# ScalarE's order in a fused four-stage kernel: 8-bit copies ahead of two norms, and the attention's last norms moved into the last stage

## The diff under test

In stage B, the two norms that ScalarE took right behind a block's last gate copy and square (`g16`, `sq`) now come behind the two 8-bit copies of the next block. The other two keep their place behind the last `u16`. In stage C, the last block's four norms get a job of their own, `("norms", 7)`; the plan puts it behind stage D's job `("x", 2, 3)`, so ScalarE takes them after `hh` of block 1, the four `xh` of block 2 and stage D's norms of block 0, and before `hn` of block 2. VectorE's, GpSimd's and TensorE's orders stay as they are.

```diff
             if kind == "x":
                 act_order.append(("x8", *name[1:]))
+                if name[2] == 1:
+                    act_order += norms[:2]
+                    norms = norms[2:]
             elif kind == "g":
                 act_order += [("g16", *name[1:]), ("sq", *name[1:])]
-                if name[1:] != (NB - 1, pairs - 1):
-                    act_order += norms[:2]
-                    norms = norms[2:]
...
-    order += [("L", NB - 1)] + [("y", NB - 1, c) for c in range(CH)]
+    order += [("L", NB - 1)] + [("y", NB - 1, c) for c in range(CH)] + [("norms", NB - 1)]
...
-    for n, name in enumerate(order):
+    pe_order = order[:-1]
+    for name in order:
...
-        counts.append((name, (n + 1, len(act_order), len(dve_order), len(pool_order))))
-    dve_order += [x for steps, _ in later for x in steps]
-    act_order += [x for _, steps in later for x in steps]
-    counts[-1] = (name, (len(order), len(act_order), len(dve_order), len(pool_order)))
+        elif kind == "norms":
+            act_order += [x for _, steps in later for x in steps]
+        if name == pe_order[-1]:
+            dve_order += [x for steps, _ in later for x in steps]
+        counts.append((name, (len(pe_order) if kind == "norms" else pe_order.index(name) + 1, len(act_order), len(dve_order), len(pool_order))))
...
-        plan += part("C", ("L", last), ("y", last, 1)) + part("D", ("h", 1), ("rr", 0, 1)) + part("C", ("y", last, 1), None)
-        plan += part("D", ("rr", 0, 1), None)
+        plan += part("C", ("L", last), ("y", last, 1)) + part("D", ("h", 1), ("rr", 0, 1)) + part("C", ("y", last, 1), ("y", last, CH - 1))
+        plan += part("D", ("rr", 0, 1), ("x", 2, DC - 1)) + [("C", ("norms", last))] + part("D", ("x", 2, DC - 1), None)
```

More of the change, by code:

```diff
@@ L1158, in stage_c @@
     L = Steps(s.sem("c_pool"), pool_order, 0)
-    M = Steps(s.sem("c_pe"), order, 0)
+    M = Steps(s.sem("c_pe"), pe_order, 0)
     reader = {"mx": (V, "mx"), "mb": (A, "mb"), "s": (V, "sub"), "pv": (V, "ol"), "L": (V, "rl"), "y": (V, "y"), "bias": (V, "bias")}
@@ L1162, in stage_c @@
     n_s = n_m = 0
-    for name in order:
+    for name in pe_order:
         kind, i = name[0], name[1]
@@ L1380, in tensor_engine @@
             last.then_inc(*M.done(*name))
-    return dict(order=order, pe=order, act=act_order, dve=dve_order, pool=pool_order, cuts=cuts_of(counts), banks=banks, uses=uses, free=free,
+    return dict(order=order, pe=pe_order, act=act_order, dve=dve_order, pool=pool_order, cuts=cuts_of(counts), banks=banks, uses=uses, free=free,
                 M=M, A=A, V=V, L=L, sync=sync_engine, gpsimd=pool_engine, vector=vector_engine, scalar=scalar_engine, tensor=tensor_engine,
```

## The program it belongs to

```python
x = _layernorm(x + linear_attention(x))    # stage A: 16 heads, chunks of 64
x = _layernorm(x + gated_ffn_fp8(x))       # stage B: gelu(x8 @ Wg0) * (x8 @ Wg1), cast to 8 bits, @ Wl
x = _layernorm(x + causal_attention(x))    # stage C: one head of 128, softmax over 4096 keys
x = _layernorm(x + moe_low_rank(x))        # stage D: x @ W_base + shared + top-2 of 6 rank-16 experts
```

## Where the time went without the edit

| what | value |
|---|---|
| time, median of 3 runs | 1512.45 us (1510.84 to 1513.06) |
| the profiled execution's own time, and its span | 1513.4 us, 1511.7 us |
| TensorE (PE) busy | 1460.7 us, 97% |
| VectorE (DVE) busy | 1007.6 us, 67% |
| ScalarE (ACT) busy | 734.6 us, 49% |
| GpSimd (POOL) busy | 344.1 us, 23% |
| mean granted clock of TensorE | 0.991 |

### One profiled run, no edit

One profiled execution on the slowest core, in us unless ns is written; L12 is line 12 of the kernel. 1 busy time (PEld: TensorE's weight loads), 2 busy tenths in 40 slices (PEclk: granted clock), 3 DMA queues, 4 the chain that ended last, 5 costly groups with the idle time before them and its releaser, 6 DMA issues.

```text
span 1511.7 us, 23833 instructions
## 1 busy us (share of the span) xinstructions
PE 1460.7 (97%) x9472; PEld 1003.0 (66%) x9472; DVE 1007.6 (67%) x1966; ACT 734.6 (49%) x1039; POOL 344.1 (23%) x259
## 2 busy tenths in 40 slices
PE   8999999999999999899999999999999999999998
PEld 6677777777777776444554554557666666677886
DVE  3355545464646467788778778776888888566665
ACT  4443333333333335778867877864434444432333
POOL 0021212111202123000000000001667777750001
PEclk9999999999999999999999999999999999999999
DMA  7203030313120251001101100012200000000112
GB/s 271 81 28 110 28 110 28 111 48 90 56 93 17 88 189 42 16 0 57 56 3 54 56 29 29 1 42 88 66 0 1 1 0 1 0 1 29 56 56 84
DMA packets 43904, 79.93 MB, mean 53 GB/s; under 512 B 7073, under 2 KB 14881, under 8 KB 42386
## 3 DMA queue, kind: packets, MB, share of 16 engines
q1 hardware_dynamic: 43794, 78.41, 15.3%
HBM read 53.24 MB, written 25.17 MB: 52 GB/s over the span
## 4 chain that ended last, share of the span: by engine, by line
PE 60%; issue 20%; DVE 14%; POOL 3%; ACT 3%; DMA 0%; SPq 0%; POOLq 0%; DVEq 0%; ACTq 0%
PE psum L125 12%; PE psum L127 11%; PE psum L126 11%; PE psum L1371 5%; PE psum L1003 3%; PE psum L1010 2%; PE psum L616 2%; DVE sm L464 2%; PE psum L642 2%; PE psum L631 2%; PE psum L637 2%; POOL c_ls L1220 1%; PE psum L1349 1%; DVE c_bs L1321 1%; DVE c_mx L1292 1%
## 5 line engine op out<-in xcount | busy, mean ns | idle before, releaser
L1003 PE MATMUL psum<-early,high 128*128 128x512 fp8e4 x1024 | 235.7, 382 | 7.0 <-DVE low_r L975 4.2
L1003 PEld LDWEIGHTS psum<-early,high 128*128 128x128 fp8e4 x1024 | 98.8, 99 | 127.7 <-issue 7.8
L1220 POOL TENSOR_TENSOR c_ls<-c_ls,c_pr 128x512 f32<-128x512 f32 (+2 forms) x136 | 162.1, 1192 | 57.8 <-ACT c_pr L1265 48.4
L410 POOL TENSOR_TENSOR rms<-ms,mhalf 128x16 f32<-128x16 f32 x30 | 87.8, 2927 | 342.6 <-DVE ms L473 342.6
L1265 ACT ACTIVATE c_pr<-c_sc 128x512 f32<-128x512 f32 (+2 forms) x144 | 85.3, 595 | 150.3 <-DVE c_sc L1307 148.2
L1371 PE MATMUL psum<-c_pr,V 128*128 128x512 f32 (+2 forms) x288 | 138.7, 564 | 5.5 <-ACT c_pr L1265 3.8
L125 PE MATMUL psum<-Qh_r,Kh 128*128 128x512 f32 (+1 forms) x272 | 139.1, 511 | 0.0
L1010 PE MATMUL psum<-high,b_act 128*128 128x512 fp8e4 x512 | 117.5, 383 | 2.2 <-DVE Ql_r L980 2.2
L1307 DVE TENSOR_TENSOR c_sc<-psum,c_mb 128x512 f32<-128x512 f32 (+2 forms) x144 | 91.8, 640 | 34.0 <-PE psum L127 23.9
L125 PE MATMUL psum<-early_r,high_r 128*128 128x512 f32 x256 | 106.8, 417 | 5.1 <-DVE early_r L436 5.1
L127 PE MATMUL psum<-Qh_r,Kl 128*128 128x512 f32 (+1 forms) x272 | 104.4, 384 | 0.0
(11 more groups left out here) (238 smaller groups left out, 3246.2 us busy)
## 6 DMA issues: line engine op xcount, KB each, us to landing
low<-x_dram SPq DMA_DIRECT2D x9, 1024.0 KB, 5.7
wst<-in_L_ffn_w_gating SPq DMA_DIRECT2D x16, 512.0 KB, 4.5
xs<-in_L_attn_x SPq DMA_DIRECT2D x8, 1024.0 KB, 7.6
xt<-in_x_turned SPq DMA_DIRECT2D x7, 1024.0 KB, 4.8
x_dram<-xs SPq DMA_DIRECT2D x7, 1024.0 KB, 4.8
x_dram<-low SPq DMA_DIRECT2D x5, 1024.0 KB, 4.3
wst<-in_L_ffn_w_linear SPq DMA_DIRECT2D x16, 256.0 KB, 4.7
high<-x_dram SPq DMA_DIRECT2D x4, 1024.0 KB, 6.6
```

The costliest lines, as they stand in the source:

```text
L410: nc.gpsimd.tensor_tensor(rms_of(b, c), ms_of(b, c), const["mhalf"][:, 0:H], ALU.pow).then_inc(*done)
L1003: last = t.matmul(out[:, h, :], w8g[:, tile + k, (2 * m + h) * P:(2 * m + h + 1) * P], x8[:, u, k, :], start=k == 0, stop=k == DC - 1)
L1220: nc.gpsimd.tensor_tensor(ls[:, i % 2, q0:], ls[:, i % 2, q0:], pr[:, g % SLOTS, q0:], ALU.add).then_inc(*L.done(*name))
```

## Measured

About level: a run takes 0.39% less time than it did.

The changed kernel takes 1506.51 us (median of 7 runs, 1505.62 to 1507.84) against 1512.45 us (7 runs, 1510.84 to 1513.98). The ratio is 0.9961, with a 95% interval of 0.9951 to 0.9971. The profiled executions span 1504.8 us and 1511.7 us, 6.9 us apart.

A forecast was written before the change was run, and what follows sets the result against it. TensorE, busy for 97% of the span, was taken as the bound, so only its small losses could be won back. 3.5 us (feed-forward) plus 2.4 us (handover) gave 5.9 us, hence 1506.5 us, range 1503.5 to 1509.8 us.

The forecast's parts named there:

- The handover term: Entering the last stage: VectorE subtracts about 1.9 us earlier, small copy loses up to 0.8 us, matmuls may quicken; 2.4 us.
- The feed-forward term: Six feed-forward block ends: ScalarE's 0.65 us wait before the norms vanishes, TensorE follows; about 0.6 us each, 3.5 us.
- The strongest way to the other side: Last stage: four norms delay its small steps 2.94 us, feed-forward gaps only move; about 1515 us, slower chance 0.03.

The follow-up runs named there:

- the filled down product: Kernel before, with 17 identity transposes on TensorE in the 2.2 us wait ahead of the last feed-forward block's first down product: 1511.94 us against 1512.71 us.

## Review

### Why the sum came out at the measured time, and which step of it was wrong

The prediction was 1506.5 us, within 1503.5 to 1509.8 us, and 1506.51 us was measured. ScalarE's order was changed in two places, and neither of their two terms measured what was forecast.

**Main cause.** The largest part of the 5.94 us, nearly half, is the handover from the attention to the last stage: 2.96 us, the same in the traces of the changed kernel and of a kernel with this part alone, which took 1508.20 us against 1512.85 us. It has three pieces. The copies of the turned block no longer stand behind a 9.47 us wait and four norms, so the first product of the turned block can start 2.05 us earlier (6.56 us instead of 8.61 us behind c_nb, the last figures for the attention's norms). TensorE's wait falls from 3.26 to 1.43 us, and with it goes a fall of its granted clock, which held for nine of the next twelve matmuls: filling the old wait with idle transposes, and changing nothing else, won 1.52 us in that place and took the kernel from 1512.71 to 1511.20 us. Against this, the four norms now delay the small copy and cost 0.48 us; 0.13 us is left over, which no run takes apart (2.05 + 1.52 - 0.48 - 0.13 = 2.96).

**The handover term: right in mechanism, a little too small.** The forecast had 2.4 us from an earlier subtraction by VectorE (1.9 us, measured 2.05 us), up to 0.8 us of new wait at the small copy (measured 0.48 us), and matmuls that may come back to speed. They came back in full, 1.52 us; the forecast gave them no size of their own, and 2.4 us leaves 1.3 us for them beside the full 0.8 us of wait. The Trainium skill, "TensorE: Matmul & The Clock Gate", section "What's actually happening", says that the gate's ratio is set by how busy the engine has been recently and knows two states, 1.2 and 2.4 GHz; the trace agrees: from 1381.9 to 1384.9 us, behind the 3.26 us of idle time, the granted clock was 0.50, the lower level, and with the wait filled it was 1.00 over the whole 12 us from 1374 us, against a mean of 0.86 before.

**The feed-forward term: the step that failed.** The forecast gave each of six block ends 0.6 us, 3.5 us in all, because ScalarE loses 0.65 us in front of the norms and TensorE was thought to follow ScalarE from there to a later wait of 0.61 us, the one behind low_r, VectorE's rest of the turned, normed block, whose rounded first half ScalarE makes. Measured are 0.80 us once and 0.17 us five times, 1.65 us. ScalarE does start everything at the block's end without the loss, but it then stands 0.64 us for TensorE's gate product before it gets to low_r's first half: it has caught up. It had caught up there before the change too: in both traces its copy of that gate product starts 3.66 us behind the start of the products. The low_r wait is made afresh, by the gate product, its copy, square and tanh, the up copy and the rounding copy, one after the other. With two of the four norms left out of the changed kernel ScalarE had 1.52 us less to do at each block's end, and the low_r waits still totalled 4.1 us, against 4.1 us with them and 4.2 us before the change. Only the wait right at the block's end was to be had. The forecast read 0.40 us there, but 0.26 us of that idle time stayed when the copies were ready, so 0.14 us of it was the wait; a whole ordinary block gives 0.17 us. The first of the six is different: no products of the attention stand between the block's last up product and the next block's gate product, so the copies' place in the queue shows. TensorE's wait there fell from 2.72 to 0.56 us. But then two new waits, 0.22 and 1.04 us, appear behind the gate copy and the up copy, since ScalarE is the limit in that block, and 0.80 us is what remains.

**What filled the hole.** 1.65 + 2.96 = 4.6 us; the median moved by 5.9 us. The missing 1.3 us are not in any step that was moved. In the two traces the largest difference outside the moved steps lies at a product of the last feed-forward block: 5.31 us before, 3.63 us after, behind the same wait of 2.2 us, with the granted clock of the 8 us around it at 0.79 and at 1.00. The stage B order alone and the handover alone both showed the kept clock there as well, and both medians were better than their moved steps by about 2 us (3.75 against 1.65, and 4.65 against 2.96), so the two parts alone add up to more than the whole. The single runs point the same way: their mean granted clock was 0.990 to 0.993 in all 56 runs of the kernel before that were taken beside these, and 0.994 to 0.996 in the seven of the changed kernel. Part of that are falls behind the two waits that the change shortened, the 3.26 us at the handover and the 2.72 us of the first block end. But the kernel with the handover alone keeps the 2.7 us wait, and its four runs at 0.992 took 1510.2 to 1510.8 us, 2.5 us less than the kernel before by their median, which is near the 2.96 us of the moved steps; its five runs at 0.994 to 0.996 took 1507.2 to 1508.2 us. With the handover's wait filled and no order changed, two of eleven runs stand apart in the same way (1508.3 and 1508.8 us at 0.995, the others 1510.3 to 1511.9 us at 0.993 and 0.994). So what exceeds the moved steps goes with the clock kept, and in the handover-alone kernel it is kept in more of the few runs. That it is the down product's fall that filled the hole rests on single traces, one of each reordered kernel with the clock kept there and two of the kernel before with the fall. Filling the wait kept the clock in the trace, but the median's ratio, 0.9996 (0.9987 to 1.0005), doesn't tell a gain from none. How often this fall comes, and why it should depend on ScalarE's order elsewhere, stays open. The sum met the measured time only because a feed-forward term twice too large made up for a handover term 0.6 us too small and for this share, which was not forecast.

**The strongest way to the other side**, that the four norms would hold the last stage's chain of small steps for their whole 2.92 us, did not come as a loss, though the copy was held: its product ended at 1377.65 us, just after the norms had started, and the copy began at 1380.25 us, behind them. TensorE had twelve other products to do in that time, up to 1380.40 us, and waited 0.48 us.

### What to carry to other kernels

When one engine's lost time is traded for another's, follow the queue up to the place where it next waits for the engine that sets the end: everything won before that place is kept only up to there. Put a price on the wait in front of the bottleneck engine and on the work behind it as well, since behind an idle stretch the same matmuls may cost half as much again (sixteen of them took 5.31 us and 3.63 us here, behind the same 2.2 us). And take a difference between two traces apart by block periods: a piece that lies where nothing was changed is not the change's until a run of one part alone says so.

### What the runs showed of the hardware that was not expected

- Whether TensorE's clock falls behind a wait is not settled by the wait's length alone. Behind 3.3 us it fell in all four traces that had it at the handover (the kernel before twice, stage B's order alone, the filled down product). Behind 2.7 us in block 2 it fell in three of five (0.81 against 1.00 granted over 9 us), and behind 2.2 us ahead of the down product in three of six. In the four traces that had both of the shorter waits it fell behind both (three) or behind neither (one). Even behind 1.85 us, at 631 us, it fell in two traces of eight (0.51 and 0.52 granted over the next 3.2 us, 1.00 in the other six). The kernel with the handover alone has runs in two groups 2 us apart or more, and the longer group has the lower mean clock (0.992 against 0.994 to 0.996), with steps up to the handover that are those of the kernel before. The Trainium skill, "TensorE: Matmul & The Clock Gate", section "What's actually happening", says that the gate's window is "free-running", so that the same kernel sees a different number of slow matmuls at its start from run to run. That would suit these runs, but none of them varies by itself where in its window a wait falls.
- Transposes of the identity, in a wait, were enough to keep the clock: 24 of them, 2.78 us of work in a wait of 3.3 us, brought the stretch behind it from 7.16 us to 5.64 us. This is one trace; the four without the filling all had the fall there.
- In block 2 of stage B, where ScalarE is the limit, a fall of the clock cost nothing. The first 32 matmuls took 8.77 us with it and, with the handover alone changed, 7.08 us without it, and the block's period was 53.57 and 53.55 us.
